# Second layer's normalisation on ScalarE and its modulation on VectorE, instead of VectorE and GpSimd

### What is the reference?

```python
h = _layernorm(x, axis=-1) * (1 + ca) + sa      # (x - mean) / sqrt(var + eps)
x = x + ga * _L1_attn_ref(h, L1_attn_w_attn, L1_attn_w_proj)   # 16 heads of 8 columns, causal
h = _layernorm(x, axis=-1) * (1 + cb) + sb
x = x + gb * _L1_ffn_ref(h, ...)                # gate, best 2 of 8 experts
```

### What does the change do?

In the second layer ScalarE computes x * root + shift with one activation per tile of 128 rows, where the scale is the root and the bias is shift = -mean * root; VectorE computes the shifts by two small operations at the end of step_roots. VectorE then multiplies by the scale row and adds the offset row in place. These modulations stand in VectorE's list between the third and the fourth maximum, on either side of the residual's multiply. GpSimd's two functions are no longer called in this layer. The first layer is as it was.

```diff
-        ROOTS = (22, 21)
+        ROOTS = (22, 23)
@@ GpSimd, step of layer 1
                         stage(0, mask, 0, 1)
-                        stage(3, front)
                         stage(0, mask, 0, 2)
                         stage(1, values)
                         stage(4, combine_y)
                         stage(0, mask, 1, 0)
-                        stage(-2, back)
                         stage(0, mask, 1, 1)
@@ ScalarE
+                def normalized(b, at, dst, done):
+                    act.wait_ge(q["roots_dve"], b.index(ROOTS[1], ROOTS[1] * (2 if at == 0 else 7)))
+                    for t in range(2):
+                        nc.scalar.activation(dst[:, t, 0:D], Xt[:, ds(b.index(S, t * D), D)], ACT.Identity,
+                                             scale=roots[:, 0, at + t:at + t + 1], bias=shift[:, at + t:at + t + 1]).then_inc(done, 1)
+
+                def front_norm(b):
+                    wait(act, q["hT_psum"], b.index(1, -1))
+                    normalized(b, 0, hF[b.parity], q["xn_ready"])
+
+                def back_norm(b):
+                    wait(act, q["h2_out"][b.parity], b.half * 16)
+                    wait(act, q["h2T_psum"], b.index(1, -1))
+                    normalized(b, 2, hB[b.parity], q["xn2_ready"])
@@ ScalarE, step of layer 1
                         stage(0, exponential, 0, 1)
+                        stage(3, front_norm)
                         stage(2, copy_h)
+                        stage(-2, back_norm)
                         stage(0, exponential, 0, 2)
@@ VectorE, step_roots
                         rsqrt(chain["r"], *sources)
+                        if l == 1:
+                            chain["r"].link(*[V.scalar_tensor_tensor(shift[:, at:at + 2], mv[:, :, 0], -1.0, roots[:, 0, at:at + 2], ALU.mult, ALU.mult)
+                                              for mv, at in ((mvF, 0), (mvB, 2))])
@@ VectorE
+                def modulated(b, v, done, scale, offset, ready):
+                    V.tensor_tensor(v, v, scale.unsqueeze(1).to_broadcast([P, 2, D]), ALU.mult).then_inc(done, 1)
+                    dve.wait_ge(done, b.index(1, 1))
+                    V.tensor_tensor(v, v, offset.unsqueeze(1).to_broadcast([P, 2, D]), ALU.add).then_inc(ready, 1)
+
+                def front_modulated(b):
+
+                    dve.wait_ge(q["xn_ready"], b.index(2, 2))
+                    dve.wait_ge(q["front_in"][b.parity], b.half * 32 + 32)
+                    m_ = modF[b.parity]
+                    modulated(b, hF[b.parity][:, :, :], q["front_scaled"], m_[:, D:2 * D], m_[:, 0:D], q["h_ready"])
+
+                def back_modulated(b):
+                    dve.wait_ge(q["xn2_ready"], b.index(2, 2))
+                    m_ = modB[b.parity]
+                    modulated(b, hB[b.parity][:, :, :], q["back_scaled"], m_[:, 2 * D:3 * D], m_[:, D:2 * D], q["h2_ready"])
@@ VectorE, step of layer 1
-                        stage(3, front_norm)
                         stage(1, maxima, 0, 1)
                         stage(-1, back_values)
-                        stage(-2, back_norm)
                         stage(1, maxima, 1, 2)
                         stage(1, maxima, 2, 3)
+                        stage(3, front_modulated)
                         stage(-1, back_residual)
+                        stage(-2, back_modulated)
                         stage(1, maxima, 3, 6)
```

More of the change, by code:

```diff
@@ L174, in adaln_kernel @@
         mvB = sb("mvB", [P, 2, 2])
+        shift = sb("shift", [P, 4])
         hB = [sb(f"hB{i}", [P, 2, D]) for i in range(2)]
@@ L232, in adaln_kernel @@
                     "up_act", "z_ready", "mid_psum", "s_ready"))[l]
-            for name in own + ("roots_dve", "front_pool", "xn_ready", "h_ready", "hT_psum", "hT_ready", "qkv_psum",
+            for name in own + ("roots_dve", ("front_pool", "front_scaled")[l], "xn_ready", "h_ready", "hT_psum", "hT_ready", "qkv_psum",
                                "qkv_ready", "qk_ready", "v_ready", "o_ready", "ot_psum", "y_ready", "yT_psum", "yT_ready", "proj_psum",
-                               "rec_ready", "attn_ready", "x1_ready", "back_pool", "xn2_ready", "h2_ready", "h2T_psum", "h2T_ready",
+                               "rec_ready", "attn_ready", "x1_ready", ("back_pool", "back_scaled")[l], "xn2_ready", "h2_ready", "h2T_psum", "h2T_ready",
                                "router_psum", "logits_ready",
```

### Where does the old version spend its time?

One profiled execution on the slowest core, in us unless ns is written; L12 is line 12 of the kernel. 1 busy time (PEld: TensorE's weight loads), 2 busy tenths in 40 slices (PEclk: granted clock), 3 DMA queues, 4 the chain that ended last, 5 costly groups with the idle time before them and its releaser, 6 DMA issues.

```text
span 2272.9 us, 47961 instructions
## 1 busy us (share of the span) xinstructions
PE 1735.3 (76%) x16508; PEld 1240.2 (55%) x16508; DVE 1312.6 (58%) x3722; ACT 1060.5 (47%) x1771; POOL 1233.7 (54%) x1630
## 2 busy tenths in 40 slices
PE   4778877773578999658888888888884569999980
PEld 1445544452258888535555555555552258888770
DVE  6888888877921221135666666666656923333326
ACT  2998889982622222114444344444441623333327
POOL 3556555651054454256676776767631047777760
PEclk6999999986579999959999999999996569999995
DMA  2111111100046666410111111111100046666557
GB/s 60 29 44 43 33 44 43 43 20 16 0 137 180 188 185 184 120 29 25 41 35 40 38 34 39 34 40 33 35 19 11 0 160 196 191 194 193 179 143 221
DMA packets 129941, 187.66 MB, mean 83 GB/s; under 512 B 18379, under 2 KB 102607, under 8 KB 129760
## 3 DMA queue, kind: packets, MB, share of 16 engines
q1 hardware_dynamic: 103328, 145.65, 20.8%
q0 software_dynamic: 17728, 35.43, 6.9%
q10 hardware_dynamic: 8704, 4.20, 0.6%
HBM read 154.73 MB, written 31.39 MB: 82 GB/s over the span
## 4 chain that ended last, share of the span: by engine, by line
PE 40%; DVE 34%; DMA 10%; issue 9%; POOL 3%; ACT 2%; ACTq 0%; DVEq 0%; SPq 0%; POOLq 0%
DMA probs_all<-exp 8%; PE ps L1088 8%; PE ps L1112 6%; DVE QKx L1276 5%; PE ps L1098 4%; PE ps L906 4%; PE ps L926 3%; PE ps L910 3%; DVE roots L1173 2%; PE ps L832 2%; DVE roots L1168 2%; DVE roots L1174 2%; PE ps L921 2%; PE ps L950 2%; DVE QKx L1280 2%
## 5 line engine op out<-in xcount | busy, mean ns | idle before, releaser
L478 POOL TENSOR_SCALAR_AFFINE_SELECT probs_all<-probs_all 128x512 f32<-128x512 f32 (+1 forms) x384 | 303.1, 794 | 315.5 <-ACT probs_all L670 189.5
L1088 PE MATMUL ps<-xT,probs_all 128*128 128x256 f32 x1136 | 284.0, 394 | 45.6 <-DMA probs_all<-exp 23.1
L670 ACT ACTIVATE probs_all<-ps 128x1024 f32<-128x1024 f32 x192 | 196.7, 1025 | 241.4 <-PE ps L906 139.2
L1088 PEld LDWEIGHTS ps<-xT,probs_all 128*128 128x128 f32 x1136 | 207.9, 193 | 88.4 <-issue 44.4
L1452 DVE COPY xT<-ps 128x256 f32<-128x256 f32 x142 | 60.3, 425 | 311.5 <-PE ps L1076 311.5
L1276 DVE TENSOR_REDUCE QKx<-ps 128x4 f32<-128x1024 f32 x128 | 156.9, 1226 | 121.8 <-PE ps L926 120.9
L1112 PE MATMUL ps<-probs_all,tanh 128*128 128x128 f32 x1704 | 214.4, 276 | 1.8 <-DVE yo L1468 1.2
L1112 PEld LDWEIGHTS ps<-probs_all,tanh 128*128 128x128 f32 x1704 | 207.9, 192 | 6.1 <-issue 1.5
L591 POOL DMA_INDIRECT QKx<-h_dram,gat_i x142 | 138.4, 974 | 133.6 <-DVE gat_i L1445 90.6
L667 ACT ACTIVATE probs_all<-tanh 128x1024 f32<-128x1024 f32 x192 | 198.7, 1075 | 0.0
L658 ACT ACTIVATE tanh<-ps 128x1024 f32<-128x1024 f32 x192 | 186.7, 1034 | 12.4 <-PE ps L857 12.4
(11 more groups left out here) (215 smaller groups left out, 3719.9 us busy)
## 6 DMA issues: line engine op xcount, KB each, us to landing
probs_all<-exp SPq DMA_DIRECT2D x71, 707.0 KB, 4.3
probs_all<-exp SPq DMA_DIRECT2D x71, 512.0 KB, 4.2
modB<-mod_dram SPq DMA_DIRECT2D x64, 192.0 KB, 3.1
y_dram<-yo SPq DMA_DIRECT2D x71, 128.0 KB
modF<-mod_dram SPq DMA_DIRECT2D x64, 128.0 KB, 3.5
h_dram<-hB SPq DMA_DIRECT2D x64, 128.0 KB, 3.2
probs_all<-y_dram SPq DMA_DIRECT2D x32, 256.0 KB, 3.8
X<-x SPq DMA_DIRECT2D x32, 128.0 KB, 2.8
```

The lines of the kernel that those rows point to most:

```text
L478: nc.gpsimd.affine_select(out=v, in_=v, compare_op=ALU.is_ge, fill=0.0, base=0, pattern=[[0, v.shape[1]], [1, P]], channel_multiplier=-1). ...
L670: nc.scalar.activation(dst, ps[:, 0:2, :].rearrange("p a b -> p (a b)"), ACT.Exp, scale=QK_SCALE).then_inc(q["exp_done"][f], 1)
L1088: last = nc.tensor.matmul(o[:, f * ST:(f + 1) * ST], we[j.slot(4)][:, f * P:(f + 1) * P], xT[j.phase % 2][:, :], start=True, stop=True)
```

### How long did it take before?

| | |
|---|---|
| time, median of 3 | 2278.12 us |
| profiled execution: its time, its span | 2275.49 us, 2272.9 us |
| TensorE matmul busy | 1735.3 us (76%) |
| VectorE busy | 1312.6 us (58%) |
| ScalarE busy | 1060.5 us (47%) |
| GpSimd busy | 1233.7 us (54%) |
| chain that ended last, by engine | TensorE 40%, VectorE 34%, DMA 10%, issue 9%, GpSimd 3%, ScalarE 2% |

### What did the forecast say?

The prediction took the VectorE-TensorE relay in the second layer's attention steps as the bound: some 28 steps at 2.3 us late less 0.2 us credit make 59 us, taken as 54, giving 2332 us, range 2295 to 2352.

### Faster or slower?

New time over old: 1.0298, so slower.

The kernel after takes 2346.64 us (median of 4 runs, 2345.08 to 2353.76) against 2280.42 us for the kernel before in the same comparison: a ratio of 1.0298, 95% interval 1.0269 to 1.0328, so 66.2 us slower. The profiled execution took 2346.99 us with a span of 2345.2 us.

What follows compares the result with a forecast made beforehand.

Steps and rivals of the forecast that it cites:

- The chain is a relay of VectorE and TensorE through one pair of PSUM banks: Second layer's attention steps, about 22.2 us each: each of six row maxima empties the banks that TensorE's next group fills.
- ScalarE has room: Second layer's attention steps: ScalarE's gaps have room for four short activations, leaving VectorE as the question.
- Front normalisation off VectorE: 0.2 us a step: Ahead of the first maximum: 0.60 us leaves VectorE, two small shift operations replace it; 0.2 us a step credited.
- The four operations don't fit the gap of 1.66 us even undisturbed, by 0.3 us: Between third and fourth maximum: four operations of 0.425 us, links and residual need about 1.95 us, 0.3 us too much.
- VectorE's and GpSimd's operations exclude each other in SBUF: Read from a VectorE operation on four columns: 0.59 us, ending when GpSimd's mask of 0.64 us ended.
- Each of the four waits for one whole GpSimd operation: Between third and fourth maximum: modulations wait for GpSimd operations of 1.03 and 0.72 us; fourth maximum about 2.3 us late.
- The earlier start of the combination: GpSimd, without its modulation, starts combining about 1.5 us earlier than 1429.08, so its operations lie over the gap.
- the prediction's own way to the other side: Gathered rows land late, the combination misses the gap, 0.3 us is covered: 2274 us; chances 0.05 faster, 0.06 same.
- Exclusion and gap: Second layer's attention steps: some 28 at 2.3 less 0.2 us make 59 us, taken as 54 for shorter waits.

### Why was the prediction right, and where its sum was off?

The prediction said slower, 2332 us within 2295 to 2352, because VectorE's four modulating operations would wait for GpSimd's combination. The time was 2346.64 us, 66.2 us slower. **The main cause is that wait and what follows from it: with only the order of GpSimd's list changed, so that the combination comes behind both masks, the same operations took 2295.4 us, 51.2 us less (48.8 us less when each is taken against the kernel before of its own comparison).**

- *The chain is a relay of VectorE and TensorE through one pair of PSUM banks, so a late maximum delays everything.* Held. TensorE's matmuls behind the fourth maximum waited 2.07 us in a step at full clock, where they had waited 0.47 us, and the steps grew from 22.23 to 24.62 us in the mean.
- *ScalarE has room.* Held. With ScalarE's normalisation alone and the modulation left on GpSimd the kernel took 2281.15 us, against 2279.54 for the kernel before.
- *Front normalisation off VectorE: 0.2 us a step.* Nearly: in that run the commonest step was 22.02 us instead of 22.17. It did not show in the time: six of 26 steps there ran at a mean clock of 0.92 to 0.94 and took 22.97 us or more.
- *The four operations don't fit the gap of 1.66 us even undisturbed, by 0.3 us.* Consistent with the runs. With the combination behind both masks one modulation still met a mask; the gap was 2.19 us, and that meeting took 0.27 us of it, which leaves 1.92 us against the 1.95 us of the sum (the operations' durations add up to 2.12 us, but they overlap a little). No run had all four undisturbed in a full step, so 0.3 us stays an estimate.
- *VectorE's and GpSimd's operations exclude each other in SBUF.* Right. It had been read from one root operation of 0.59 us that ended with a mask. After the change the modulations took 0.67 to 0.82 us in the mean instead of 0.425, while the residual's multiply, with one operand in PSUM, stayed at 0.41. The Trainium skill states this in "SBUF — State Buffer", section "SBUF: two separate sides": VectorE, when it has two inputs in SBUF, and GpSimd, when it reads SBUF, take turns on one pair of ports, each for a whole instruction. The trace agrees, with a modulation of 0.96 us that ended 0.28 us after GpSimd's operation of 1.04 us.
- *Each of the four waits for one whole GpSimd operation, so the fourth maximum is 2.3 us late.* The pattern was right, the size too large: this is the term of the sum that was off. In a step at full clock each modulation ended 0.27 to 0.29 us after another of the combination's four operations, but the four took 3.10 us together instead of 1.70, so the waits cost 1.4 us and not the 2.0 us that the sum left for them beside its 0.3. The gap was 3.36 us instead of 1.66, so the maximum came 1.7 us late, and the step was 1.47 us longer (23.64 instead of 22.17). The earlier start of the combination, put at 1.5 us, was nearly right: it began 0.49 us before the first modulation, where before it began 0.81 us after the same point, 1.3 us earlier. In four of 24 steps the gathered rows landed so late that it began 0.5 to 0.8 us after the first modulation; in one of them the gap was 2.88 us, 1.2 us more than before. That is the prediction's own way to the other side, and it came only in part.
- *Not in the sum at all: TensorE's clock.* The longer wait made TensorE idle for about 2 us in one piece, and the granted clock fell from 1.00 to between 0.90 and 0.95 in the mean of 100 us, in stretches of some 3 to 7 us at 1.2 GHz. With ten transposes more in the wait, doing nothing new, the clock stayed at 0.97 to 1.00 and the kernel took 2322.94 us, 23.7 less. The Trainium skill, "TensorE: Matmul & The Clock Gate", section "What's actually happening", says that recent activity of TensorE decides its clock; the trace agrees, since more work in the wait gave a higher clock and less time.

So the mechanism was foreseen, but that the time fell inside the range was partly luck: two errors had opposite signs. Exclusion and gap were put at 54 us and cost about 43 (2322.94 less 2279.54, at nearly full clock), and 24 us of clock were not foreseen. The 51 us that parting the engines gave back contain most of both, since most of the clock's fall follows from the wait. Not all of it does: with the modulation left on GpSimd, six of 26 steps still ran at a mean clock of 0.92 to 0.94, where the kernel before had none, and no run shows why.

### What carries over to other kernels?

Before an elementwise operation with two SBUF operands is moved to VectorE, look at what GpSimd does in the same stretch: busy shares of 58% and 54% say nothing, but one stretched VectorE operation that ends with a GpSimd one does, and price the move by GpSimd's durations, not by VectorE's. If the move must be made, place the two lists so that GpSimd's arithmetic falls where VectorE reads PSUM, and check what GpSimd's list waits for: moving the combination one place in the order gained nothing here, two places gave back about 50 of 66 us. Then ask what a new wait of TensorE does to its clock, because the slower matmuls are paid on top of the wait.

### What did the runs show of the hardware that was not expected?

- The exclusion is not even. VectorE's modulations grew from 0.425 to between 0.67 and 0.82 us, GpSimd's operations of the same size beside them only from 0.725 to between 0.78 and 0.79. So nearly the whole price was paid by VectorE. No run shows what decides who pays.
- An idle piece of 1.91 us in TensorE, in a step where it was otherwise busy for most of the time, was followed by more than 6 us at 1.2 GHz. Other steps with a wait of 2.07 us kept 2.4 GHz throughout (steps of 23.64 us at a clock of 1.00), so a step's length varied up to 26.7 us with the same work, and no run shows what sets these steps apart. An idle piece of 1.02 us each step left the clock at 0.97 to 1.00.
